# One-layer language-model tower on one core: the rounding of the FFN weights moves from VectorE pieces to small ScalarE ops spread over the attention loop

## The chip, the cores and the metric

The kernel runs on one core of one Trainium2 chip. The metric is device time in microseconds (us) from start to end of one execution, the median of several. The core has TensorE (PE, matmuls), VectorE (DVE), ScalarE (ACT), GpSimd (POOL) and SyncE (SP, transfers). They run their own instruction streams and meet at semaphores.

## What is computed

The reference, cut to its steps (B=2, S=2048, width 256, FFN width 768, 8 heads of 32):

```python
h = base_weight[x] + (lora_A[x] @ lora_B) * 2.0
n = layernorm(h)
q, k, v = n @ Wq.T, n @ Wk.T, n @ Wv.T                # per head
o = causal linear attention(q, k, v)                  # chunked scan over a running state
o = rmsnorm(o / max(|sum(q * cumsum(k))|, 1), norm_w)
h = h + o @ Wo.T
x = act_qdq(layernorm(h))                             # 16-bit fake quantisation, one scale per tensor
up   = act_qdq(x @ lpbq_dequant(w_up).T)
gate = act_qdq(x @ lpbq_dequant(w_gate).T)
...                                                   # sigmoid, products, each fake-quantised
h = h + act_qdq(gate * up) @ lpbq_dequant(w_down).T

def lpbq_dequant(w):                                  # the part that the change touches
    wb = w.reshape(O, I // 32, 32)
    s  = max(max(|wb|, axis=-1) / 7, 1e-12)           # one step for each block of 32
    wq = clip(round(wb / s), -8, 7) * s
```

## The kernel before

The tokens are cut into 32 tiles of 128 rows (`TILES`), in groups of four (`GT`). The first half of the program, some 290 us, is a software pipeline over the tiles: gather of the embedding rows, LayerNorm, Q/K/V, causal attention, the output projection, the second LayerNorm. `run_pipeline` gives each engine one function `iteration(g, u)`, called for tile number i = 4g + u. In iteration i an engine works on several tiles at once: on tile i+1 (first norm), i (projections), i-1 (scores), i-2 and i-3 (attention output), i-4 (second norm). Iterations -2 to 7 are written out (`FILL` = 8), 8 to 23 are a hardware loop over g with the four values of u written out, 24 to 31 are written out again (`TAIL` = 8), and five more drain the pipeline. In the hardware loop slices depend on g, so their addresses are worked out by the engine's sequencer. The second half is the FFN over all tiles, pass by pass.

The order on each engine is the order in the text of its function; nothing reorders it. Beside the tiles, the first half prepares the FFN weights. The three matrices lie in one buffer `ffn_nat` (in `xregion`), each 128 rows by 1536 columns, which is 48 blocks of 32 (`BLOCKS`). DVE does the whole work:

- largest absolute value of each block (L1053, `block_maxima`), a matrix per op, in iterations 0, 1 and 2; in iteration 2 also the matrix maxima (L1065), the steps (L1068) and their reciprocals (L1069) for all 144 blocks at once;
- times reciprocal (L1088, `times_step`), then rounding by adding and subtracting a large number (L1096, `to_integers`): whole matrices of 1536 columns in iterations 3, 4 and 5, and pieces of 384 columns in u = 0, 2, 3 of the hardware loop;
- matrix maxima picked (L937, L940) in iteration 3, powers of two for fp16 (L1025 to L1032) in iteration 4, and the steps times these powers (L1080);
- integers times step: nine pieces of 512 columns (L1088), one in each of iterations 24 to 30 and two in 31.

On DVE this work stands in `iteration` at one place, the line `if i in weight_steps`: behind the two masked score halves (L1215) and, where u is 1, behind `part_lora` (L973 to L981), and ahead of the sum of squares of tile i-2 (L1248, L1251), which POOL waits for to form `onorm`, and of the low part of the normed tile i+1 (L1165), for which PE waits with L1507 and the last part of K and V (L1527). ACT ends an iteration with the high part of the normed tile i+1 (`xn_hi`) and the copy `quant<-side_ps` of tile i-4; it begins the next one with the copies of K, V and Q, released by L1527. All its copies go through the helper at L675.

Behind the tiles PE turns the finished weights (L1481, iterations 32 to 34), ACT copies them out of PSUM as the fp16 high part and DVE takes the low part (L1175).

## Time and profile before

| | us |
|---|---|
| median of 3 runs (579.92 to 581.2) | 580.24 |
| the profiled execution | 581.03 |
| its span, first to last instruction | 578.9 |
| busy in the span: PE / DVE / ACT / POOL | 529.2 / 435.9 / 345.8 / 217.6 |

The span stands for one execution, which took 581.03 us: 2.1 us lie outside the span, and this execution is 0.8 us over the median. Busy shares are averages over stages with different limits, so the first half has to be read tile by tile. "Idle before" in a row is the time for which the engine stood still just ahead of it, with the instruction that released it.

### The profile page before, as it was taken

What the parts mean: (1) busy time and instruction counts of PE and PEld (TensorE: products, weight loads), DVE (VectorE), ACT (ScalarE), POOL (GpSimd) and SP (SyncE); (2) the same over time, 40 slices, a digit from 0 to 9 for tenths busy, and PEclk for the clock granted to TensorE, in tenths of its full rate; (3) what the DMA queues carried; (4) which work ended last, traced back from release to release, by engine and by line L of the source; (5) the groups of instructions that cost most, each with busy time, mean ns of one, the idle gap of its engine ahead of it and who ended that gap; (6) DMA issues with size and microseconds to landing.
All of it is one profiled execution on the core that took longest, in us unless ns stands there. A gap on an engine that the chain in (4) does not pass through costs nothing.

```text
span 578.9 us, 11744 instructions
## 1 busy us (share of the span) xinstructions
PE 529.2 (91%) x3943; PEld 351.2 (61%) x3943; DVE 435.9 (75%) x849; ACT 345.8 (60%) x586; POOL 217.6 (38%) x259
## 2 busy tenths in 40 slices
PE   3669899999999999998789999998898999999997
PEld 2347678787878787887534444443333444368886
DVE  7676888888888888887635446699999999925442
ACT  1424355555555554553435665899993977689870
POOL 6546577777777775444300000155552000000000
PEclk9988899999999999999979999999999999989999
DMA  3510111111111111000000000000000000023443
GB/s 100 179 32 20 29 37 32 38 37 37 37 37 37 37 39 29 29 20 19 19 11 0 1 0 0 0 0 1 0 1 1 0 1 0 0 74 109 158 133 108
DMA packets 18992, 20.85 MB, mean 36 GB/s; under 512 B 2704, under 2 KB 17680, under 8 KB 18960
## 3 DMA queue, kind: packets, MB, share of 16 engines
q1 hardware_dynamic: 16160, 16.01, 8.5%
q0 software_dynamic: 2560, 4.33, 2.9%
q8 instruction: 18, 0.29, 0.2%
q10 hardware_dynamic: 240, 0.10, 0.1%
q14 instruction: 14, 0.11, 0.1%
HBM read 12.04 MB, written 8.39 MB: 35 GB/s over the span
## 4 chain that ended last, share of the span: by engine, by line
PE 63%; DVE 16%; issue 10%; POOL 7%; ACT 3%; DVEq 0%; DMA 0%; POOLq 0%; ACTq 0%
PE side_ps L1633 6%; PE scores_ps L1567 4%; PE scores_ps L1701 3%; PE scores_ps L1706 3%; PE scores_ps L1702 3%; PE side_ps L1701 3%; PE side_ps L1706 3%; PE side_ps L1702 3%; POOL big L669 3%; PE side_ps L1678 2%; PE side_ps L1527 2%; PE side_ps L1585 2%; DVE big L1215 2%; PE side_ps L1789 2%; PE side_ps L1790 2%
## 5 line engine op out<-in xcount | busy, mean ns | idle before, releaser
L675 ACT ACTIVATE big<-side_ps 32x66 f32<-32x66 f32 (+4 forms) x265 | 81.0, 321 | 62.1 <-PE side_ps L1585 17.3
L675 ACT ACTIVATE quant<-big,scales 128x1536 int16<-128x1536 f32 (+3 forms) x52 | 75.6, 1463 | 13.2 <-DVE scales L958 13.2
L675 ACT ACTIVATE big<-side_ps,scales 128x256 f32<-128x256 f32 x96 | 38.9, 472 | 62.0 <-PE side_ps L1527 61.0
L637 POOL TENSOR_TENSOR onorm<-sumsq,minus_half 128x8 f32<-128x8 f32 x32 | 53.3, 1667 | 35.8 <-DVE sumsq L1251 35.8
L1633 PE MATMUL side_ps<-big 128*128 128x33 f32 x512 | 59.8, 272 | 0.0
L1633 PEld LDWEIGHTS side_ps<-big 128*128 128x128 f32 x512 | 59.7, 192 | 0.0
L1330 DVE TENSOR_REDUCE absmax<-big 128x1 f32<-128x1536 f32 (+1 forms) x32 | 55.9, 1749 | 2.5 <-DVE big L1390 1.6
L1215 DVE TENSOR_TENSOR big<-scores_ps,xregion 128x512 f32<-128x512 f32 x64 | 43.6, 681 | 1.6 <-PE scores_ps L1567 1.6
L1165 DVE SCALAR_TENSOR_TENSOR big<-side_ps,big 128x256 f16<-128x256 f32 x64 | 26.9, 420 | 17.5 <-ACT big L675 16.8
L1701 PE MATMUL scores_ps<-xregion,up_hi 128*128 (+1 forms) x96 | 36.5, 380 | 3.6 <-DVE up_absmax L1337 2.3
L662 POOL TENSOR_SCALAR gate_hi<-quant 128x512 f32<-128x512 int16 x15 | 9.3, 618 | 80.4 <-ACT quant L675 78.2
L615 POOL TENSOR_TENSOR rstd<-vareps,minus_half 128x2 f32<-128x2 f32 (+1 forms) x37 | 25.0, 675 | 38.5 <-DVE vareps L1152 38.3
L1701 PE MATMUL side_ps<-xregion,up_hi 128*128 (+1 forms) x96 | 36.5, 380 | 2.8 <-DVE up_absmax L1337 2.8
L675 ACT ACTIVATE xregion<-quant 128x1536 f16<-128x1536 int16 (+3 forms) x27 | 32.8, 1214 | 7.7 <-PE side_ps L1795 3.9
L1702 PE MATMUL scores_ps<-xregion,up_lo 128*128 (+1 forms) x96 | 36.4, 379 | 0.0
L1702 PE MATMUL side_ps<-xregion,up_lo 128*128 (+1 forms) x96 | 36.4, 379 | 0.0
L588 POOL DMA_INDIRECT big<-in_L_tok_lora_A,lora_slot x32 | 33.1, 1033 | 7.1 <-issue 6.0
L575 POOL DMA_INDIRECT big<-in_L_tok_base_weight,idx_slot x32 | 32.6, 1019 | 6.6 <-issue 6.3
L1405 DVE TENSOR_TENSOR xregion<-quant,xregion 128x1536 f16<-128x1536 int16 x16 | 15.3, 958 | 24.7 <-ACT xregion L675 24.7
L1135 DVE BATCH_NORM_STATS2 stats<-big 128x6 f32<-128x256 f32 (+1 forms) x64 | 27.3, 427 | 6.6
L1288 DVE TENSOR_TENSOR xregion<-quant,xregion 128x1024 f16<-128x1024 int16 (+1 forms) x8 | 5.5, 692 | 33.0 <-ACT xregion L675 33.0
L628 POOL TENSOR_TENSOR big<-big 128x264 f32<-128x264 f32 x32 | 24.3, 760 | 15.4 <-ACT big L675 8.5
(189 smaller groups left out, 1393.7 us busy)
## 6 DMA issues: line engine op xcount, KB each, us to landing
h_kept<-big SPq DMA_DIRECT2D x32, 128.0 KB
xregion<-h_kept SPq DMA_DIRECT2D x8, 512.0 KB, 4.0
out_h<-xregion SPq DMA_DIRECT2D x16, 256.0 KB, 2.3
xregion<-in_L_ffn_w_up SPq DMA_DIRECT2D x1, 768.0 KB, 4.8
xregion<-in_L_ffn_w_gate SPq DMA_DIRECT2D x1, 768.0 KB, 6.6
xregion<-in_L_ffn_w_down SPq DMA_DIRECT2D x1, 768.0 KB, 8.4
big<-in_L_tok_lora_A,lora_slot POOLq DMA_INDIRECT x32, 2.4
big<-in_L_tok_base_weight,idx_slot POOLq DMA_INDIRECT x32, 2.8
```

The source lines that it names most:

```text
L575: pool.indirect_dma_start(base_ring[:, n], None, base, bass.IndirectOffsetOnAxis(ap=idx_slot[:, n:n + 1], axis=0)).then_inc(gathered[n], 16)
L588: pool.indirect_dma_start(lora_ring[:, u], None, lora_a, bass.IndirectOffsetOnAxis(ap=lora_slot[:, u:u + 1], axis=0)).then_inc(lora_gather ...
L637: pool.tensor_tensor(onorm[:, c % 2], sumsq[:, c % 2], minus_half[:], ALU.pow).then_inc(onorm_ready, 1)
L675: return act.activation(dst, src, ACT.Copy, scale=scale)
L1135: dve.bn_stats(stats6[:, which], h_all[:, at(g * GT + c, 1), :].rearrange("p o d -> p (o d)")).then_inc(done, 1)
L1165: dve.scalar_tensor_tensor(out=parts[:, c % 2, 1], in0=turn_bank[:, 0:KD * P].rearrange("p (k n) -> p k n", k=KD), scalar=scale, in1=parts ...
L1215: dve.tensor_tensor(probs[:, (u - 1) % 2, r].rearrange("p r n t -> p r (n t)"), scores_ps[:, r, 0:NG * P], causal.rearrange("p (r n) -> p ...
L1330: dve.tensor_reduce(absmax[:, at(q * SLOTS + c, 1)], half_of(big, q, c), AX.X, ALU.max, apply_absolute_value=True).then_inc(done, 1)
L1633: last = pe.matmul(lo_bank[:, h * DV:(h + 1) * DV], probs[:, c % 2, h % HG, h // HG], v_ring[:, c % GT, h], start=False, stop=(h == H - 1) ...
L1701: pe.matmul(bank, hi[:, k, cols], xh[:, k, xs], start=(k == 0), stop=False)
L1702: pe.matmul(bank, lo[:, k, cols], xh[:, k, xs], start=False, stop=False)
L1706: last = pe.matmul(bank, hi[:, k, cols], xl[:, k, xs], start=False, stop=(k == KD - 1))
```

## The change

Rounding becomes the conversion to integers. ACT multiplies each block of 32 by its reciprocal step, given as a value per partition, and writes 32-bit integers in place: six blocks an iteration, from iteration 3 to 26 (24 pieces of 6 blocks, 144 small ACTIVATEs). DVE multiplies the integers by the steps in 24 pieces of 192 columns, one in each of iterations 8 to 31. Neither the pass of times reciprocal nor that of the rounding is left on DVE. The maxima are spread: matrix 0 in iteration 0, halves of matrix 1 in 2 and 3, halves of matrix 2 in 4 and 6; the steps of each matrix in iterations 2, 4 and 7. The matrix maxima are picked in iteration 24 and the powers of two made in 25. These no longer go into the steps; instead ACT's high copy takes them as a scale per partition and DVE's low part becomes a `scalar_tensor_tensor`.

```diff
+            def round_blocks(g, u):
+                k = u - ROUND_FROM
+                i = GT * g + k if fixed(g) else None
+                if i is not None and not 0 <= i < PIECES:
+                    return
+                if i == 0:
+                    act.wait_ge(block_steps_ready, 1)
+                elif i == FILL - 1 - ROUND_FROM:
+                    act.wait_ge(block_steps_ready, 3)
+                for b in range(PIECE):
+                    one = at(g * (GT * PIECE) + (k * PIECE + b), 1)
+                    last = copy(block_ints[:, one], blocks[:, one], rstep[:, one])
+                last.then_inc(ffn_w_rounded, 1)
...
-                    copy(w_part(n, 0), w_bank(n)).then_inc(ffn_w_hi, 1)
+                    copy(w_part(n, 0), w_bank(n), TO_F16[:, n // 3:n // 3 + 1]).then_inc(ffn_w_hi, 1)
...
                     copy(xn2_t[:, :, at((g * GT + c) * P, P)], two_blocks(turn_bank, KD)
                          ).then_inc(xn2_t_ready, 1)
+                round_blocks(g, u)
...
+            def times_step(g, u):
+                k = u - FILL
+                own = at(g * (GT * PIECE) + k * PIECE, PIECE)
+                dve.wait_ge(ffn_w_rounded, g * GT + (k + 1))
                 hold_on_constant(dve)
-                dve.tensor_tensor(blocks[:, at(first, n)], blocks[:, at(first, n)],
-                                  s[:, at(first, n)].unsqueeze(2).to_broadcast([P, n, QBLOCK]), ALU.mult
+                dve.tensor_tensor(blocks[:, own], block_ints[:, own],
+                                  step[:, own].unsqueeze(2).to_broadcast([P, PIECE, QBLOCK]), ALU.mult
                                   ).then_inc(ffn_w_pieces, 1)
...
-            weight_steps = {0: first_maxima, 1: second_maxima, 2: last_maxima, 3: pick_and_divide, 4: scales_and_round,
-                            5: lambda: times_step(rstep, BLOCKS, BLOCKS, 2)}
+            weight_steps = {0: first_maxima, 2: first_steps, 3: second_maxima, 4: second_steps, 6: third_maxima,
+                            7: lambda: block_steps(2), TILES - TAIL: pick_matrix_maxima,
+                            TILES - TAIL + 1: matrix_scales}
...
-                    dve.tensor_tensor(w_part(n, 1), w_bank(n), w_part(n, 0), ALU.subtract).then_inc(ffn_w_lo, 1)
+                    dve.scalar_tensor_tensor(out=w_part(n, 1), in0=w_bank(n), scalar=TO_F16[:, n // 3:n // 3 + 1],
+                                             in1=w_part(n, 0), op0=ALU.mult, op1=ALU.subtract
+                                             ).then_inc(ffn_w_lo, 1)
...
-                elif i is None:
-                    pieces_in_loop(g, u)
-                elif TILES - TAIL <= i < TILES:
-                    last_pieces(i)
+                if i is None or FILL <= i < TILES:
+                    times_step(g, u)
...
-                if i == 3:
+                if i == TILES - TAIL:
                     turn_maxima(3, spare_scores)
-                if i == 4:
+                if i == TILES - TAIL + 1:
                     spread_pick(3, spare_scores)
```

Three places show what moves. The first is DVE in iteration 2, from the second score half to the next tile's low part. Before (L1053 maxima, L1065 to L1069 steps of all 144 blocks):

```order
L1215 TENSOR_TENSOR big<-scores_ps,xregion 128x512
L1053 TENSOR_REDUCE big<-xregion 128x48
L1065 TENSOR_REDUCE maxima<-big 128x3
L1068 TENSOR_SCALAR big<-big 128x144
L1069 RECIPROCAL big<-big 128x144
L1248 TENSOR_SCALAR big<-big 128x8
L1251 TENSOR_REDUCE sumsq<-big 128x8
```

And now (the file's lines are shifted: L1216 is the score half, L1074 the maxima, L1078 to L1085 the steps, L1247 and L1250 the squares):

```order
L1216 TENSOR_TENSOR big<-scores_ps,xregion 128x512
L1078 TENSOR_REDUCE maxima<-big 128x1
L1084 TENSOR_SCALAR big<-big 128x48
L1085 RECIPROCAL big<-big 128x48
L1074 TENSOR_REDUCE big<-xregion 128x24
L1247 TENSOR_SCALAR big<-big 128x8
L1250 TENSOR_REDUCE sumsq<-big 128x8
```

The steps shrink from 144 columns to 48, and 24 block maxima stand behind them instead of 48 ahead of them.

The second is ACT in the hardware loop, from the squares of tile i-2 (L739) to the copies of K and V of the next iteration, released by L1527. Before:

```order
L739 ACTIVATE big<-side_ps 128x264
L675 ACTIVATE big<-side_ps 128x256
L675 ISA
L675 ACTIVATE quant<-side_ps 128x2x128
L675 ACTIVATE big<-side_ps,scales 128x256
L675 ACTIVATE big<-side_ps,scales 128x8x32
```

And now, L760 being the squares and L681 the copies; "ISA" is address work of the sequencer (the middle of the six blocks repeats):

```order
L681 ACTIVATE quant<-side_ps 128x2x128
L681 ISA x2
L681 ACTIVATE xregion<-xregion,big 128x32
L681 ISA x2
L681 ACTIVATE xregion<-xregion,big 128x32
L681 ISA x2
L681 ACTIVATE xregion<-xregion,big 128x32
L681 ISA x2
L681 ACTIVATE xregion<-xregion,big 128x32
```

Six block ops with two pieces of address work each come between the last copy of an iteration and the copies of K and V of the next.

The third is DVE in iteration 25, from the last op of `part_lora`. Before:

```order
L981 TENSOR_TENSOR big<-big 128x12x8
L1088 TENSOR_TENSOR xregion<-xregion,big 128x512
L1248 TENSOR_SCALAR big<-big 128x8
L1251 TENSOR_REDUCE sumsq<-big 128x8
L1165 SCALAR_TENSOR_TENSOR big<-side_ps,big 128x256
```

And now (L1003 is the last of `part_lora`):

```order
L1003 TENSOR_TENSOR big<-big 128x12x8
L1047 TENSOR_SCALAR scales<-scores_ps 128x3
L1049 TENSOR_SCALAR scales<-scales 128x3
L1050 TENSOR_SCALAR scales<-scales 128x3
L1051 TENSOR_SCALAR scales<-scales 128x3
L1053 TENSOR_SCALAR scales<-scales 128x3
L1054 TENSOR_SCALAR scales<-scales 128x3
L1120 TENSOR_TENSOR xregion<-xregion,big 128x192
L1247 TENSOR_SCALAR big<-big 128x8
```

The six small ops on the powers of two, which stood in iteration 4, come in ahead of the piece, and the piece shrinks from 512 columns to 192.

## Rows read from the trace of the kernel before

**Rows 1.** Busy time by stage: stretch, length, then engines, granted TensorE clock:

```profile
34.00:45.00 11.00, 9.23 (x75) 6.95 (x74) 7.14 (x15) 3.92 (x13) 4.02 (x5) 0.81 0.04 12
89.00:209.00 120.00, 118.32 (x1202) 96.21 (x1203) 105.91 (x303) 65.16 (x211) 87.14 (x101) 1.00 0.13 37
```

**Rows 2.** Timeline, DVE, iterations 1 to 5: start, duration, op [idle before]:

```profile
38.94 1.74 DVE L1053 TENSOR_REDUCE big<-xregion 128x48 f32<-128x1536 f32 x1
...
42.41 0.18 DVE L1248 TENSOR_SCALAR big<-big 128x8 f32<-128x8 f32 x1
...
50.35 0.27 DVE L937 TENSOR_REDUCE top<-scores_ps 3x1 f32<-3x128 f32 x1
...
52.46 0.15 DVE L1248 TENSOR_SCALAR big<-big 128x8 f32<-128x8 f32 x1
...
59.28 0.15 DVE L1025 TENSOR_SCALAR scales<-scores_ps 128x3 f32<-128x3 f32 x1
...
61.95 0.17 DVE L1248 TENSOR_SCALAR big<-big 128x8 f32<-128x8 f32 x1
...
70.42 1.75 DVE L1088 TENSOR_TENSOR xregion<-xregion,big 128x1536 f32<-128x1536 f32 x1
72.09 0.17 DVE L1248 TENSOR_SCALAR big<-big 128x8 f32<-128x8 f32 x1
```

**Rows 3.** Chain of work that ended last, iteration 1: start, us, what:

```profile
31.79 1.66 DVE big L1053
```

**Rows 4.** Timeline, ACT, iterations 1 and 5, the high part of the next tile:

```profile
31.09 0.38 ACT L675 ACTIVATE big<-side_ps 128x256 f16<-128x256 f32 x1 [1.34 <-PE side_ps L1662]
...
70.64 0.38 ACT L675 ACTIVATE quant<-side_ps 128x256 f32<-128x256 f32 x1
```

**Rows 5.** Timeline, ACT, K/V/Q copies that open iterations 13 to 16:

```profile
125.97 1.20 ACT L675 ACTIVATE big<-side_ps,scales 128x256 f32<-128x256 f32 x3 [1.45 <-PE side_ps L1527]
133.68 1.21 ACT L675 ACTIVATE big<-side_ps,scales 128x256 f32<-128x256 f32 x3 [1.93 <-PE side_ps L1527]
141.20 1.20 ACT L675 ACTIVATE big<-side_ps,scales 128x256 f32<-128x256 f32 x3 [1.66 <-PE side_ps L1527]
148.43 1.20 ACT L675 ACTIVATE big<-side_ps,scales 128x256 f32<-128x256 f32 x3 [1.45 <-PE side_ps L1527]
```

**Rows 6.** Timeline, ACT, FFN stage, two ops reading SBUF, back to back:

```profile
370.23 1.56 ACT L675 ACTIVATE quant<-big,scales 128x1536 int16<-128x1536 f32 x1
371.69 1.47 ACT L675 ACTIVATE big<-big 128x1536 int32<-128x1536 f32 x1
```

**Rows 7.** Groups by shape, first half: op, shapes, count | busy us, mean ns | idle:

```profile
L675 ACT ACTIVATE big<-side_ps 32x66 f32<-32x66 f32 x128 | 27.9, 218 | 13.8 <-PE side_ps L1626 12.6
...
L1041 DVE SCALAR_TENSOR_TENSOR xregion<-scores_ps,scales,xregion 128x512 f16<-128x512 f32 x3 | 2.1, 744 | 0.0
...
L1175 DVE TENSOR_TENSOR down_lo<-scores_ps,down_hi 128x512 f16<-128x512 f32 x3 | 1.9, 681 | 0.0
```

**Rows 8.** Timeline, POOL and DVE, iteration 10, around a piece in the loop:

```profile
108.31 0.76 POOL L628 TENSOR_TENSOR big<-big 128x264 f32<-128x264 f32 x1
...
108.63 0.87 DVE L1088 TENSOR_TENSOR xregion<-xregion,big  x1
...
109.42 0.16 DVE L1248 TENSOR_SCALAR big<-big 128x8 f32<-128x8 f32 x1
```

**Rows 9.** Timeline, DVE, iterations 25 and 31, the last pieces:

```profile
221.90 0.69 DVE L1088 TENSOR_TENSOR xregion<-xregion,big 128x512 f32<-128x512 f32 x1
222.50 0.17 DVE L1248 TENSOR_SCALAR big<-big 128x8 f32<-128x8 f32 x1
...
265.95 1.58 DVE L1088 TENSOR_TENSOR xregion<-xregion,big 128x512 f32<-128x512 f32 x2
267.45 0.17 DVE L1248 TENSOR_SCALAR big<-big 128x8 f32<-128x8 f32 x1
```

More of the change, by code:

```diff
@@ L1043, in low_attn_weights, with block_maxima, block_steps, first_steps @@
                                              ).then_inc(attn_w_lo, 1)
[L1045 to L1046 removed]
             def of(w, values):
[L1050 to L1053 removed]
+                return values[:, w * BLOCKS:(w + 1) * BLOCKS]
+            def block_maxima(w, part=0, parts=1):
+                n = BLOCKS // parts
+                own = slice(w * BLOCKS + part * n, w * BLOCKS + (part + 1) * n)
+                return dve.tensor_reduce(step[:, own], blocks[:, own], AX.X, ALU.max, apply_absolute_value=True)
+            def block_steps(w):
+                largest = dve.tensor_reduce(maxima[:, w:w + 1], of(w, step), AX.X, ALU.max)
+                if w == 2:
+                    largest.then_inc(maxima_ready, 1)
+                    dve.wait_ge(maxima_ready, 2)
+                else:
+                    link(largest)
+                link(dve.tensor_scalar(of(w, step), of(w, step), 1.0 / QMAX_W, MIN_SCALE, ALU.mult, ALU.max))
+                dve.reciprocal(of(w, rstep), of(w, step)).then_inc(block_steps_ready, 1)
             def first_maxima():
                 dve.wait_ge(ffn_w_loaded, 16 * 3)
[L1057 removed]
+                link(block_maxima(0))
+            def first_steps():
+                block_steps(0)
+                block_maxima(1, 0, 2)
             def second_maxima():
[L1060 to L1069 removed]
+                link(block_maxima(1, 1, 2))
+            def second_steps():
+                block_steps(1)
+                block_maxima(2, 0, 2)
+            def third_maxima():
+                link(block_maxima(2, 1, 2))
             def pick_matrix_maxima():
@@ L1078, in matrix_scales @@
                                    ffn_maxima_read))
-                for w in range(3):
-                    last = dve.tensor_scalar(of(w, fstep), of(w, step), TO_F16[:, w:w + 1], None, ALU.mult)
-                link(last)
-            def times_step(s, first, n, pieces):
-                if not fixed(pieces) or pieces:
-                    dve.wait_ge(ffn_w_pieces, pieces)
+            def times_step(g, u):
+                k = u - FILL
+                own = at(g * (GT * PIECE) + k * PIECE, PIECE)
+                dve.wait_ge(ffn_w_rounded, g * GT + (k + 1))
```

52 lines of the change are left out of this document (10 added, 42 removed).

## Prediction

> **What bounds the kernel now.** I read the busy time by stage first, then the chain of waits, then the timelines of DVE and ACT. In the hardware loop PE is busy 118.3 of 120.0 us at the full granted clock, DVE 105.9, ACT 65.2 [rows 1]. So in the middle of the first half there is nothing to win by taking work off DVE, and ACT looks as if it had room. In the fill it is the other way round: in the stretch from 34 to 45 us PE is busy 9.2 of 11.0 us at a granted clock of 0.81 [rows 1], and DVE's weight ops stand in the chain that ended last, the maxima of matrix 1 with 1.66 us in iteration 1 [rows 3]. The timeline shows why: iterations 2, 3, 4 and 5 each hold between the second score half and L1248 a block of weight work of 3.47, 2.11, 2.67 and 1.67 us (38.94 to 42.41, 50.35 to 52.46, 59.28 to 61.95, 70.42 to 72.09) [rows 2], and everything that the next iteration waits for, the squares' sum and the low part of the next tile, stands behind it. The fill is therefore where the change can pay, the loop is where it can cost.
>
> **Part 1, the fill (iterations 1 to 7, DVE).** Iteration 1 loses 1.66 us [rows 3]. ACT's high part of the next tile, which L1165 also waits for, is there at 31.09 + 0.38 = 31.47 [rows 4], before the maxima even start at 31.79, so nearly all is saved: 1.5. In iteration 2 the 3.47 us are 1.66 of maxima and 1.81 of steps for 144 columns. Steps of 48 columns lie between a third of that, 0.60, and all of it, 1.81; I take 0.83, nearer to the third, because even an op of 8 columns takes 0.15 to 0.18 [rows 2] and there are three. Half a matrix of maxima is 0.87 (half of 1.66 and a little fixed cost). So 1.70 stands where 3.47 stood; 1.8 less, of which I count 1.5, since ACT's squares of tile i-2 must also be there. Iteration 3: 2.11 becomes one half of maxima that is waited for, 0.95: 1.15 less. Iteration 4: 2.67 becomes 1.70: 0.95 less. Iteration 5: 1.67 becomes nothing; ACT's copy ends at 70.64 + 0.38 = 71.02 [rows 4], so L1165 can start a full microsecond before 72.1 and somewhat more than that is lost from the wait: 1.4 less. Sum of the savings: 6.5. Added are 0.95 in iteration 6 and 0.83 and a wait, 0.9, in iteration 7, which had no weight work. The loop shows how much DVE work PE covers (part 2, about 0.5 us), so 0.9 of the 1.85 is paid; the bounds are 0 and 1.85. The fill gives **-5.6**, between -6.5 and -2.8 (the low end if PE or ACT is late next in every one of these iterations and half is lost). The two small PE ops of the matrix maxima move from iterations 3 and 4 to 24 and 25 at the same price: 0. A shorter wait may also spare the lower clock; at 0.81 over 11 us that is worth at most 2 us [rows 1], which I leave to the range.
>
> **Part 2, the hardware loop, DVE.** From one opening of ACT to the next, iterations 13, 14 and 15 take 7.71, 7.52 and 7.23 us [rows 5]. Iteration 13 (u = 1) holds `part_lora` and no piece, 14 (u = 2) a piece of 384 columns, 15 (u = 3) a rounding piece; 7.23 is PE's own length. The piece of iteration 14 takes 0.79 from start to start (108.63 to 109.42 in iteration 10, the same code) [rows 8] and costs 0.29 over 7.23, so about 0.5 us of DVE work is covered by PE. A new piece of 192 columns: a piece of 512 takes 0.60 from start to start (221.90 to 222.50) [rows 9], one of 1536 takes 1.67 [rows 2], hence 1.04 ns a column, and 192 columns take 0.27. By that slope 384 would take 0.47 where 0.79 is seen; POOL's L628 runs from 108.31 to 109.07 over its start [rows 8], and I read the 0.32 as time held by it. The new piece starts at the same place, so it takes between 0.27 and 0.59, and I take 0.59 in u = 0, 2 and 3. Against the pieces of before that is 0.2 less in u = 2 (0.79 to 0.59), about nothing in u = 0 and 3, and 0.27 more in u = 1, where `part_lora` already goes beyond the cover and L628 is over. With 0.1 beyond the cover at one or two places: +0.15 a group of four, four groups, **+0.5**, between -0.8 and +3.6 (0.15 in each of 24 pieces).
>
> **Part 3, ACT, iterations 3 to 26.** Six block ops stand ahead of the copies of K and V. What is behind them in the queue is the whole next iteration, and PE's transposes of K wait for it. The gap is 1.45 to 1.93 us [rows 5]. Price of one op: the three copies of 256 columns with a scale per partition take 1.20 for three of 0.47, so 0.37 apart [rows 5]; an op of 1536 columns with such a scale is followed after 1.46 [rows 6]; that gives 0.86 ns a column and 0.17 for 32 columns. The other end is an op that doesn't overlap its neighbour: 1.56 less 1504 columns is 0.27 [rows 6], and the smallest ops of this kernel, 32x66, take 0.218 each without a scale [rows 7]. I take 0.20: six are 1.2 us, inside the smallest gap. **0**, between 0 and +0.2 an iteration. No row shows two pieces of address work ahead of so short an op; that is the open risk (rival A).
>
> The smallest ACT rows here, 0.218 us for 66 columns [rows 7], are nearly all fixed cost. The Trainium skill speaks against cutting work so fine: "VectorE: DVE Perf Modes", section on the TRN2 errata, says that an op reading SBUF pays a fixed latency each time and that many small tiles pay it each, and asks for 512 elements or more. "ScalarE: Activation LUTs", section "What ACT_TABLE_LOAD costs", puts the fixed part at 186 ns, 93 more for a scale held in memory, 0.833 ns a column and 93 ns of overlap; by that an estimate for one block op is 0.31 us long and 0.21 from the next, six take 1.37 us, and the sum would stay the same, since that too is less than the gap.
>
> **Part 4, the last eight tiles and the drain.** Iteration 25: the piece shrinks from 0.60 [rows 9] to 0.27, and six small ops come in ahead, each some 0.15 and a gap of 0.05 [rows 2], 1.2 together: +0.87. It holds `part_lora`, so it is beyond PE's cover like iteration 13: **+0.9**. Iteration 24 trades 0.60 for 0.27 and the pick of 0.4: 0. Iterations 26 to 30 lose 0.33 each, under PE's cover: 0, down to -1.6. Iteration 31: two pieces took 1.50 (265.95 to 267.45) [rows 9], now 0.27, 1.2 less, and the sum of squares that starts the last long waits comes earlier; ACT's squares are next and I count **-0.8**. In the drain nine low parts get a scalar: 744 ns for such an op against 681 without [rows 7], 0.06 each, **+0.5**; ACT's nine high copies get longer too, hidden while DVE is the later one, otherwise +0.8.
>
> **Sum.** -5.6 + 0.5 + 0 + 0.9 - 0.8 + 0.5 = -4.5. The profiled execution took 581.03 us, so 576.5; it is 0.8 over the median, so the forecast for the median is **575.7 us**.
>
> **Rivals.** (A) ACT becomes the bound of the loop, and the kernel is slower. If the sequencer's address work isn't hidden behind ops of 32 columns, six of them outlast the gap of 1.45 and what slack PE has behind the copies of K and V, at most 0.3. It cancels the gain of 4.5 from 4.5 / 24 = 0.19 an iteration, which is 1.94 us for six, 0.32 each; at 0.35 each it is 0.35 an iteration, +8.4: **584 us**. For it: twelve pieces of address work an iteration with no row to show their price. Against it: in the hardware loop ACT's one address-dependent copy shows no gap today, and six ops have to cost 60 % more than I take. Chance 0.12. The errata rule of the page named above would lead here as well, if the fixed latency came without overlap.
> (B) DVE's piece in every iteration costs 0.15: 24 x 0.15 = 3.6 in place of 0.5, **578.8** to 579.5 us. For it: the piece of 384 columns that is held by POOL. Against it: the pieces get smaller. Chance 0.10.
> (C) The fill gives half, because PE at the lower clock or ACT is late next: -2.8, **578.5 us**. For it: the clock of 0.81. Against it: the high parts are early in iterations 1 and 5. Chance 0.12.
> The forecast, 573.2 to 577.7, has 0.66.
>
> **Range and chances.** 573.0 to 580.2 leaves out A and a few hundredths below. Within 0.2 % (1.16 us, about what a measurement of this kernel can tell from no change) is 579.1 to 581.4: a part of B and of C, 0.11. Faster by more: 0.77. Slower by more: 0.12.
>
> **What would show it.** Right: in the changed profile iterations 1 to 5 are shorter by 1 to 1.5 us each, the loop's iterations stay at 7.2 to 7.7 us, ACT still stands idle for some 0.2 us or more ahead of the copies of K and V, and the block ops are 0.20 apart. Wrong: no idle time is left there and PE's transposes of K wait for ACT (A); the wait of PE's L1507 for DVE grows in u = 0, 2, 3 (B); the fill's iterations shorten by less than 0.7 each (C). A loop that gets shorter would say that PE's 7.23 is no floor.

## The result and the profile after

| | before | after |
|---|---|---|
| median, us | 580.31 (4 runs, 579.92 to 581.2) | 572.07 (4 runs, 571.63 to 573.21) |
| the profiled execution | 581.03 | 573.21 |
| its span | 578.9 | 571.4 |
| busy PE / DVE / ACT / POOL | 529.2 / 435.9 / 345.8 / 217.6 | 522.9 / 430.2 / 376.7 / 217.1 |

The ratio is 0.9849, with a 95% interval of 0.9817 to 0.988: the kernel is faster by 8.2 us, and the time lies 0.9 us below the low end of the predicted range. The direction was right, the size was too small. Five more executions of the changed kernel, run later beside other kernels, had a median of 573.11 (against 580.3 for the kernel before), 0.1 us inside the range. The miss is small, and two sets of executions of one kernel can differ by 1 us.

PE's line L1526 (L1527 before), the last part of K and V, runs once per tile with two matmuls, so the starts of the first of them measure the length of each iteration. Worked out from those starts in the two timelines, in us:

| stretch | before | after | difference |
|---|---|---|---|
| iterations 0 to 7 (from 21.8) | 66.48 | 57.29 | -9.2 |
| iterations 8 to 23, hardware loop | 119.31 | 120.77 | +1.5 |
| iterations 24 to 30 | 53.49 | 53.36 | -0.1 |
| iteration 31 and the drain, to the first FFN scale (L980, before L958) | 33.87 | 33.12 | -0.75 |
| FFN gate stage, to its next scale | 71.90 | 73.01 | +1.1 |
| all that follows | | | 0 |

The page after, busy time by engine:

```profile
PE 522.9 (92%) x3943; PEld 347.3 (61%) x3943; DVE 430.2 (75%) x854; ACT 376.7 (66%) x730; POOL 217.1 (38%) x259
```

The trace after, busy time by stage (stretch, length, then each engine's busy time in the order PE, PEld, DVE, ACT, POOL, the granted TensorE clock, DMA). The first two lines answer to [rows 1]:

```profile
34.00:45.00 11.00, 10.50 (x115) 9.02 (x108) 8.16 (x21) 5.81 (x21) 7.56 (x9) 1.00 0.08 18
79.04:199.81 120.77, 117.35 (x1185) 95.63 (x1184) 105.98 (x305) 84.55 (x305) 87.92 (x101) 1.00 0.13 36
286.29:359.30 73.01, 70.05 (x311) 29.79 (x309) 35.70 (x36) 42.09 (x37) 0.00 (x0) 0.98 0.00 0
```

Two readings. From 34 to 45 us PE was busy 9.23 us at a granted clock of 0.81 before; now it is busy 10.50 at 1.00. So the stretch gained more than DVE's time: it also gained speed of PE. In the loop ACT has 20 us more work than before and DVE's total is unchanged, yet the stretch is 1.5 us longer. The experiments take these two apart.

The fill, iteration by iteration, in us (the third line is the first experiment, the kernel before with its clock kept up):

```
iteration              0     1     2     3     4     5     6     7
before              5.10  7.17  9.53 10.04  9.50 10.14  7.64  7.36
after               5.26  5.47  6.75  7.53  8.44  7.77  8.13  7.94
before, kept warm   5.28  6.94  8.17  8.74  9.51  9.44  7.64  7.36
```

The trace after, timeline of DVE in iteration 2, where [rows 2] had 3.47 us between the second score half and L1248: start, duration, op [idle before]:

```profile
35.40 0.69 DVE L1216 TENSOR_TENSOR big<-scores_ps,xregion 128x512 f32<-128x512 f32 x1
36.00 0.19 DVE L1078 TENSOR_REDUCE maxima<-big 128x1 f32<-128x48 f32 x1
36.23 0.19 DVE L1084 TENSOR_SCALAR big<-big 128x48 f32<-128x48 f32 x1
36.45 0.45 DVE L1085 RECIPROCAL big<-big 128x48 f32<-128x48 f32 x1
36.82 0.90 DVE L1074 TENSOR_REDUCE big<-xregion 128x24 f32<-128x768 f32 x1
37.95 0.17 DVE L1247 TENSOR_SCALAR big<-big 128x8 f32<-128x8 f32 x1 [0.23 <-ACT big L760]
```

The steps of 48 columns take 36.00 to 36.82, that is 0.82 (0.83 was taken), and the half maxima 0.90 (0.87). L1247 then waits 0.23 for ACT's squares: the next engine is late by that little, as the prediction had allowed.

### The profile page after: what moved, and what is told of

It reads as the page before. It is cut to its first block, busy times and chain, and to the rows that moved or that the text cites. A ratio compares the mean times of both kernels' runs of the same rounds, so it can differ in the third digit from the quotient of the medians.

```text
span 571.4 us, 12108 instructions
## 1 busy us (share of the span) xinstructions
PE 522.9 (92%) x3943; PEld 347.3 (61%) x3943; DVE 430.2 (75%) x854; ACT 376.7 (66%) x730; POOL 217.1 (38%) x259
## 4 chain that ended last, share of the span: by engine, by line
PE 63%; DVE 15%; issue 10%; POOL 7%; ACT 4%; DVEq 1%; DMA 0%; POOLq 0%; ACTq 0%
PE side_ps L1632 7%; PE scores_ps L1566 3%; PE scores_ps L1700 3%; PE scores_ps L1705 3%; PE scores_ps L1701 3%; PE side_ps L1700 3%; PE side_ps L1701 3%; PE side_ps L1705 3%; POOL big L675 3%; PE side_ps L1677 2%; PE side_ps L1526 2%; PE side_ps L1584 2%; PE side_ps L1789 2%; PE side_ps L1617 2%; PE side_ps L1788 2%
## 5 line engine op out<-in xcount | busy, mean ns | idle before, releaser
L681 ACT ACTIVATE big<-side_ps 32x66 f32<-32x66 f32 (+4 forms) x265 | 81.1, 320 | 58.7 <-PE side_ps L1584 15.6
L681 ACT ACTIVATE quant<-big,scales 128x1536 int16<-128x1536 f32 (+3 forms) x52 | 75.7, 1464 | 13.2 <-DVE scales L980 13.2
L681 ACT ACTIVATE big<-side_ps,scales 128x256 f32<-128x256 f32 x96 | 38.6, 472 | 26.4 <-PE side_ps L1526 25.7
L1216 DVE TENSOR_TENSOR big<-scores_ps,xregion 128x512 f32<-128x512 f32 x64 | 43.6, 682 | 0.6 <-PE scores_ps L1566 0.6
L681 ACT ACTIVATE xregion<-quant 128x1536 f16<-128x1536 int16 (+3 forms) x27 | 32.8, 1215 | 7.7 <-PE side_ps L1794 3.9
L681 ACT ACTIVATE xregion<-xregion,big (+1 forms) x144 | 33.0, 317 | 0.1
```

Of the source, the lines that this page charges most:

```text
L681: return act.activation(dst, src, ACT.Copy, scale=scale)
L1216: dve.tensor_tensor(probs[:, (u - 1) % 2, r].rearrange("p r n t -> p r (n t)"), scores_ps[:, r, 0:NG * P], causal.rearrange("p (r n) -> p ...
```

## Experiments on the fill: VectorE's time and TensorE's clock

PE's timeline shows what PE did before its granted clock fell. The trace before, PE's waits in iteration 2, and then the stretch that follows in windows of 1 us (the number after POOL is the granted clock):

```profile
30.62 0.44 PE L1662 MATMUL side_ps<-ident,big 128*128 128x128 f32 x2 [1.39 <-DVE big L1159]
31.53 0.39 PE L1522 MATMUL side_ps<-xregion,big 128*128 128x512 f16 x1 [0.47 <-ACT big L675]
33.89 0.37 PE L1507 MATMUL side_ps<-xregion,big 96*128 96x256 bf16 x1 [1.32 <-DVE big L1165]
```

```profile
33.00:34.00 1.00, 0.11 (x1) 0.14 (x2) 0.79 (x2) 0.00 (x0) 0.80 (x2) 0.77 0.00 0
34.00:35.00 1.00, 1.00 (x4) 0.39 (x3) 0.53 (x2) 0.00 (x0) 0.00 (x0) 0.50 0.07 4
35.00:36.00 1.00, 1.00 (x12) 1.00 (x11) 0.65 (x3) 0.84 (x2) 0.12 (x1) 0.50 0.00 0
36.00:37.00 1.00, 1.00 (x16) 0.80 (x18) 0.00 (x0) 0.47 (x1) 0.81 (x2) 0.52 0.00 0
```

PE stood for 1.39, 0.47 and 1.32 us, and then ran at the lower of its two levels (0.50, 1.2 GHz) for some 3 us. The same level stands from 43.8 to 47.2 and from 64.3 to 67.7. The waits for the low part that end iterations 2 to 5, from the same timeline:

```profile
43.48 0.27 PE L1507 MATMUL side_ps<-xregion,big 96*128 96x256 bf16 x1 [1.27 <-DVE big L1165]
53.51 0.27 PE L1507 MATMUL side_ps<-xregion,big 96*128 96x256 bf16 x1 [1.30 <-DVE big L1165]
63.02 0.27 PE L1507 MATMUL side_ps<-xregion,big 96*128 96x256 bf16 x1 [2.01 <-DVE big L1165]
73.15 0.27 PE L1507 MATMUL side_ps<-xregion,big 96*128 96x256 bf16 x1 [1.31 <-DVE big L1165]
```

So each of the three slow stretches follows such a wait, but not each wait has one: behind those of 1.30 us at 53.51 and 1.31 us at 73.15 the clock stayed at 1.00. After the change the wait for the low part in front of the first stretch is gone (1.23 and 0.48 are left at 30.58 and 31.50) and the clock is 1.00 from 24 to 76 us.

**Keeping the clock up in the kernel before.** PE gets 12 matmuls that nobody reads, ahead of the wait for the low part in iterations 2 to 6; DVE's work stays:

```diff
+                    if fixed(g) and 2 <= GT * g + c <= 6:
+                        keep_warm(12, scores_ps[:, 1, NG * P:], wq_t[:, 0, 0, 0:P], wkv_t[:, 0, 0, 0:256])
                     tile_wait(pe, xn_lo_ready, g, c)
```

> The kernel before, with nothing changed on DVE or ACT; PE only gets twelve more small matmuls of 256 columns in each of iterations 2 to 6, where it waits for the low part of the tile. They write a spare part of a score bank that nobody reads. Theory 1 (the clock): in the kernel before the granted clock falls to 1.2 GHz three times in the fill (33.8 to 37, 43.9 to 47.8, 64.6 to 67.5 us), each time behind a wait of PE of 1.3 us or more; filled waits keep it at 2.4 GHz, and the fill gets 2.5 to 4 us shorter although DVE does as much as before: 576.5 to 578.5 us. Theory 2 (only DVE's work counts, the waits behind it are what a shorter block of work gives back): the fill stays as long, 580 to 581 us, or a little longer by the added matmuls.

Measured: the fill takes 63.08 us in place of 66.48, -3.4, and everything behind it is as long as before to 0.1 us up to the end of the loop. The trace of this kernel, busy time by windows:

```profile
33.00:34.00 1.00, 0.99 (x10) 0.67 (x9) 0.77 (x2) 0.00 (x0) 0.78 (x2) 1.00 0.02 4
34.00:35.00 1.00, 1.00 (x14) 0.76 (x13) 0.65 (x2) 0.39 (x2) 0.00 (x0) 1.00 0.07 4
```

So in the profiled executions 3.4 of the fill's 9.2 us are clock; the other 5.8 are what the change gives at full clock. The median says less: 579.0 (10 runs, 577.49 to 581.5) against 580.26 (19 runs, 577.51 to 584.33), ratio 0.9985 with 0.9964 to 1.0006, which reaches no change. The profiled execution of the kernel before is a common one: nine of the 19 have its mean clock of 0.982 and take 580.02 to 581.25 us. Here four of ten take 577.49 to 577.61 at 0.991 to 0.993. The clock falls in other places too (at 283.7 us in the trace of this kernel) and not in every execution alike; that this is what blurs the median is likely and not shown.

**One wait put back into the kernel after.** Iteration 1 gets a pass of maxima over a whole matrix again:

```diff
-            weight_steps = {0: first_maxima, 2: first_steps, ...
+            weight_steps = {0: first_maxima, 1: lambda: link(block_maxima(1)), 2: first_steps, ...
```

> The changed kernel with one DVE op put back: the maxima of a whole matrix (128x1536) in iteration 1, waited for. It costs DVE 1.7 us in front of the low part of the next tile. Theory 1 (the clock): PE stands still for about 1.4 us again, the granted clock falls in iteration 2, and the kernel loses more than the op: 2.4 to 3.2 us. Theory 2 (DVE's work alone): 1.4 to 1.7 us.

Measured: 576.3 us (10 runs, 575.56 to 580.28), ratio 0.9939 (0.9916 to 0.9962), 4.2 more than the kernel after, or 3.2 more than its second set. That is at or above the upper end of the 2.4 to 3.2 us expected for the clock, and well above the 1.7 of DVE's work alone; in the trace the fill is 3.2 us longer. Iteration 1 is 1.70 longer (7.17), and iteration 2 is 1.50 longer (8.25) although nothing in it was changed. The trace of this kernel, PE's wait and the windows behind it:

```profile
33.98 0.37 PE L1506 MATMUL side_ps<-xregion,big 96*128 96x256 bf16 x1 [1.45 <-DVE big L1164]
```

```profile
33.00:34.00 1.00, 0.02 (x1) 0.05 (x2) 0.85 (x2) 0.00 (x0) 0.77 (x2) 0.97 0.00 0
34.00:35.00 1.00, 1.00 (x3) 0.39 (x4) 0.43 (x2) 0.00 (x0) 0.00 (x0) 0.50 0.12 4
```

A DVE op of 1.75 us in this trace (1.66 in [rows 3]) costs 1.70 where it stands and nearly as much again in the next iteration, since PE comes out of the wait at the lower clock.

**Keeping the clock up in the kernel after.** Eight matmuls that nobody reads in iterations 0 and 1, and three ahead of the wait for the low part in iterations 4 to 7:

```diff
+                    if fixed(g) and 4 <= GT * g + c <= 7:
+                        keep_warm(3, scores_ps[:, 1, NG * P:], wq_t[:, 0, 0, 0:P], wkv_t[:, 0, 0, 0:256])
...
+                    if fixed(g) and 0 <= GT * g + u <= 1:
+                        tile_wait(pe, k_t_ready, g, u)
+                        keep_warm(8, kv_bank[:, 0:256], wq_t[:, 0, 0, 0:P], wkv_t[:, 0, 0, 0:256])
```

> The changed kernel with dummy matmuls on PE in the fill: eight ahead of the turning of the normed tile in iterations 0 and 1, three ahead of the low part's wait in iterations 4 to 7. In the profile of the changed kernel the granted clock stays at 2.4 GHz in the fill anyway, but in those of the kernels with one or with nine block ops it falls once, in iteration 2, which has the same instructions in all three. Theory: the fall is near its edge there; with the waits filled it doesn't come, and the time is that of the changed kernel or 0 to 0.8 us lower, with less spread. Rival: the added matmuls stand in front of needed ones and cost 0.3 to 1 us.

Measured: 572.55 us (6 runs, 572.21 to 572.75), ratio 0.9866 (0.9842 to 0.9891). The scatter is the smallest of all kernels here, as expected, and the median isn't lower than the kernel after's 572.07, where 0 to 0.8 us less were expected: iteration 0 pays 0.72 (5.98) for the matmuls. The change itself had already raised the clock: six of nine executions of the kernel after have a mean clock of 0.992 or more, against four of 19 of the kernel before. It doesn't do so each time. Nine of the traces, of the kernel after and of kernels made from it, have its very code up to the end of iteration 2, and in four of them the clock fell at 31 to 36 us. For two of these the code is the same to the end of the fill (no piece in u = 1; twelve matmuls ahead of the FFN), and their fill is 1.7 us longer. The waits ahead, 1.18 and 0.48 us in the first of them against 1.23 and 0.48 in the kernel after, don't tell these executions apart.

## Experiments on the loop: ScalarE's block ops and VectorE's pieces

The trace after, timeline of ACT where iteration 13 opens; [rows 5] had an idle time of 1.45 us there and up to 1.93 in its neighbours:

```profile
115.86 1.37 ACT L681 ACTIVATE xregion<-xregion,big  x6
117.39 1.20 ACT L681 ACTIVATE big<-side_ps,scales 128x256 f32<-128x256 f32 x3 [0.16 <-PE side_ps L1526]
119.08 0.83 ACT L681 ACTIVATE big<-side_ps 128x256 f32<-128x256 f32 x3 [0.49 <-PE side_ps L1584]
```

```profile
L681 ACT ACTIVATE xregion<-xregion,big (+1 forms) x144 | 33.0, 317 | 0.1
```

Six block ops last 1.37 us from the first start to the last end, one is 317 ns long, hence 0.21 from start to start; I had taken 0.20. The figures of the Trainium skill's "ScalarE: Activation LUTs", section "What ACT_TABLE_LOAD costs", gave an estimate of 0.31 and 0.21, and of 1.37 for six: the trace agrees on all three. The idle time left ahead of the K/V/Q copies is 0.16 here and 0.16 to 0.21 in the openings of u = 0, 1 and 3 (0.29 once, in iteration 8), and 1.04 to 1.19 in that of u = 2; some 0.2 or more was forecast.

**One block op in place of six.** This kernel leaves out the rounding: the one op writes floats in place of integers, the other five blocks stay as they are, and DVE multiplies the floats that stand there:

```diff
-                for b in range(PIECE):
+                for b in range(1):
                     one = at(g * (GT * PIECE) + (k * PIECE + b), 1)
-                    last = copy(block_ints[:, one], blocks[:, one], rstep[:, one])
+                    last = copy(blocks[:, one], blocks[:, one], rstep[:, one])
...
-                dve.tensor_tensor(blocks[:, own], block_ints[:, own],
+                dve.tensor_tensor(blocks[:, own], blocks[:, own],
```

> The changed kernel with one block op on ACT in an iteration instead of six; the other blocks aren't rounded, and DVE multiplies the values as they are, so the output isn't the reference's. If ACT's six ops cost the loop something (its idle time ahead of the copies of K and V is down to 0.16 to 0.19 us in the shortest iterations), the loop's 16 iterations get shorter by more than 1 us in sum. If they lie wholly in ACT's idle time, as I take it, the loop stays within 0.4 us and the time within 0.6 us of the changed kernel; the 1.46 us that the loop lost are then DVE's.

Measured: 572.13 us (4 runs, 571.77 to 574.58), ratio 0.9863 (0.9847 to 0.988), and a loop of 120.76 against 120.77. ACT's extra 20 us cost the loop nothing.

**Nine block ops**, three more of 32 columns per iteration:

```diff
                 last.then_inc(ffn_w_rounded, 1)
+                for b in range(3):
+                    copy(down_hi[:, b, 0:64].bitcast(I32), ident[:, b * QBLOCK:(b + 1) * QBLOCK], minus_half[:, 0:1])
```

> The changed kernel with three more small ACT ops of 32 columns behind the six in iterations 3 to 26 (they write scratch). Three are 0.63 us at the 0.21 us between starts that the trace shows. Theory: ACT is at its edge. Of the 0.63 some 0.2 is idle time and up to 0.3 slack behind the copies of K and V, so 0.1 to 0.4 an iteration come through in the iterations with the short gap, 2 to 7 us in all. Rival: ACT still has room, and the time stays within 0.6 us.

Measured: 574.68 us (4 runs, 574.41 to 575.19), ratio 0.991 (0.9893 to 0.9927). The trace of this kernel, timeline of ACT at the same opening:

```profile
117.95 1.37 ACT L681 ACTIVATE xregion<-xregion,big  x6
119.22 0.73 ACT L681 ACTIVATE down_hi<-ident,minus_half 128x32 int32<-128x32 f32 x3
119.86 1.18 ACT L681 ACTIVATE big<-side_ps,scales 128x256 f32<-128x256 f32 x3
121.20 0.96 ACT L681 ACTIVATE big<-side_ps 128x256 f32<-128x256 f32 x3 [0.17 <-PE side_ps L1586]
```

The idle time of 0.16 ahead of the K/V/Q copies is gone, and the one behind them shrank from 0.49 to 0.17: that wait was the second cushion, 0.32. The loop is only 0.55 longer (121.32): some 0.12 more in most iterations of u = 0 and 3, nothing in u = 2, and 0.11 less in three of the four of u = 1. In the profiled execution the fill is 2.0 longer: iteration 1 by 0.61, iteration 2, with the clock at 0.50 from 32 us on, by 1.0, iteration 4 by 0.3. The first two are the clock's: they lie ahead of the first added op, and the kernel with no piece in u = 1, whose fill has no added op, is 0.72 and 0.89 longer in them in its trace, with the same fall at 31.7 us. That leaves some 0.3 for the ops in the fill. So of the 2.6 us in the median, where 2 to 7 were expected of the ops, the trace gives them about 1. The changed kernel stands with its six ops close to the edge, and on the right side of it.

What then makes the loop 1.5 us longer? By u: 7.34, 8.22, 7.32 and 7.23 us in the first group after, 7.45, 8.22, 7.33 and 7.22 in the third; before, 7.25, 7.59, 7.53, 7.23 and 7.45, 7.71, 7.53, 7.23. u = 1 grew by 0.40 to 0.63, u = 0 by some 0.1 in two groups of four, and u = 2 lost 0.2. The trace after, timeline of DVE in iteration 13 (u = 1) and 11 (u = 3); the latter answers to [rows 8]:

```profile
122.95 0.26 DVE L1003 TENSOR_TENSOR big<-big 128x96 f32 x1
123.37 0.36 DVE L1120 TENSOR_TENSOR xregion<-xregion,big  x1 [0.16 <-issue]
123.65 0.17 DVE L1247 TENSOR_SCALAR big<-big 128x8 f32<-128x8 f32 x1
```

```profile
107.36 0.67 DVE L1120 TENSOR_TENSOR xregion<-xregion,big  x1
107.94 0.16 DVE L1247 TENSOR_SCALAR big<-big 128x8 f32<-128x8 f32 x1
```

In u = 3 the piece takes 0.58 from start to start, as forecast (0.59). In u = 1 it takes 0.28, as forecast (0.27), but it also starts late: from L1003 to the next op are 0.42 us, where the same two places in the trace before are 0.18 apart (131.65 to 131.83). The idle time of 0.16 ends with "issue", so nothing that the profile shows held DVE. Together 0.52 in place of 0.27.

The late start belongs to the hardware loop. In a kernel further down, which makes the scales in iterations 30 and 31, the same piece stands behind the same four short ops in iteration 25, which is written out, so that its slice is fixed. The trace of the kernel with the scales in 30 and 31, timeline of DVE:

```profile
213.80 0.25 DVE L1003 TENSOR_TENSOR big<-big 128x96 bf16<-128x96 f32 x1
213.97 0.35 DVE L1120 TENSOR_TENSOR xregion<-xregion,big 128x192 f32<-128x192 int32 x1
214.24 0.17 DVE L1246 TENSOR_SCALAR big<-big 128x8 f32<-128x8 f32 x1
```

Here the piece starts 0.17 behind L1003, without an idle time; in the loop of the same trace it is 0.42 with 0.16 idle, in all four groups. So what costs 0.25 in the loop is the sequencer's address work for the piece, or something else that only the loop's copy of the code has.

**No piece in u = 1**: 18 pieces of eight blocks in u = 0, 2 and 3:

```diff
-                k = u - FILL
-                own = at(g * (GT * PIECE) + k * PIECE, PIECE)
-                dve.wait_ge(ffn_w_rounded, g * GT + (k + 1))
+                if u == 1:
+                    return
+                j = (0, 0, 1, 2)[u]
+                n = 8
+                own = at(g * (3 * n) + (j - 3 * FILL // GT) * n, n)
+                dve.wait_ge(ffn_w_rounded, g * GT + (j + 2 - FILL))
...
```

> The changed kernel with DVE's 24 pieces of six blocks cut into 18 of eight: one in u = 0, 2 and 3 of every group and none in u = 1, where part_lora stands. Theory: what the loop lost is this one place; iterations with u = 1 take 8.22 us against 7.71 before. Without the piece they come back to 7.7, and the 64 columns more in the other pieces (0.07 us each) are covered or cost 0.05 each: 0.3 to 0.5 us a group, over six groups 1.8 to 2.8 us less than the changed kernel. Rival: the wait moves to the other three iterations, and the time stays within 0.6 us.

Measured: 570.91 us (7 runs, 570.58 to 574.27), ratio 0.9839 (0.9814 to 0.9865). The trace of this kernel, the loop by busy time:

```profile
80.72:200.46 119.74, 118.11 (x1186) 95.58 (x1185) 105.37 (x301) 84.77 (x305) 87.06 (x101) 1.00 0.13 36
```

The loop is 1.0 shorter: u = 1 is back at 7.71 (7.65 once), 2.0 in four groups, and the larger pieces take mostly 0.07 in each of the other twelve iterations (0.27 once). The median is 1.2 us lower where 1.8 to 2.8 were expected. So the piece in u = 1 is more than the whole of the loop's 1.5 us; u = 2, with its smaller piece, had given 0.8 against it. This is the lowest median of all kernels here, but its interval overlaps that of the kernel after.

## Experiments on the last tiles and the start of the FFN

**The step of the scales from iterations 24 and 25 to 30 and 31**, where it stands at the end of the iteration; PE's wait for the turned weights is made to include it:

```diff
-                            7: lambda: block_steps(2), TILES - TAIL: pick_matrix_maxima,
-                            TILES - TAIL + 1: matrix_scales}
+                            7: lambda: block_steps(2), TILES - 2: pick_matrix_maxima}
...
                     norm_stats(g, c, 1, stats2_done, meanvar2_done)
+                if i == TILES - 1:
+                    matrix_scales()
```

> The changed kernel with the pick of the matrix maxima in iteration 30 and the six small ops on the powers of two at the end of iteration 31, where DVE waits for POOL, instead of in iterations 24 and 25. Iteration 25 takes 9.25 us in the changed kernel against 8.37 before. Theory: the six ops are wholly on the path there and wholly hidden in the new place: 1.0 to 1.3 us less than the changed kernel. Rival: in the new place they hold up the drain, whose chain also runs through DVE, and nothing is won.

Measured: 571.88 us (6 runs, 571.07 to 576.74), ratio 0.9885 (0.9842 to 0.9927). The median is 0.2 us lower where 1.0 to 1.3 were expected, but it hides two groups: three executions take 571.07 to 571.11, two take 576.7 at mean clocks of 0.98; no trace shows where the latter lost 5 us. Iteration 25 falls from 9.25 to 7.94: 1.31 for six ops that take 1.2 from start to start, so none of it was under cover there, as the prediction had said. In the trace of this kernel iteration 31 begins 1.4 us earlier, but the first FFN scale is only 0.3 earlier (285.98 against 286.29): PE waits 1.71 us for the powers of two in the iteration behind, and 0.8 of the 1.4 are gone at the next turning (268.81 against 269.43) with the clock at 1.00; at 0.50 from 279 to 282 us most of the rest goes:

```profile
259.74 0.73 PE L1567 MATMUL scores_ps<-big 32*128 32x128 f32 x16 [1.71 <-DVE scales L1047]
```

**Twelve in place of six matmuls that nobody reads ahead of the FFN**, against the lower clock at 290 to 294 us, which is the +1.1 us of the gate stage. That stage lasts 71.3 us in the eight traces of the kernel after and its variants whose clock is full there, and 73.0 in the four where it falls; in the kernel before it is 71.9, with the clock at 0.50 from 293 to 300 us, partly ahead of the stage:

```diff
-            keep_warm(6, kv_bank, gate_hi[:, 0, 0:P], gate_hi[:, 0, 0:GW])
+            keep_warm(12, kv_bank, gate_hi[:, 0, 0:P], gate_hi[:, 0, 0:GW])
```

> The changed kernel with twelve instead of six dummy matmuls of 512 columns on PE ahead of the last wait before the FFN. In the profile of the changed kernel PE stands still for 1.33 us there, and the granted clock is at 1.2 GHz from 290.3 to 293.9 us, into the first FFN matmuls. Theory: with the wait filled it stays at 2.4 GHz and the executions that had the fall lose it: 0.5 to 1.3 us less, where the profiled execution is 1.1 us over the lowest. Rival: the fall comes from the waits further ahead, and it stays, or the added matmuls come too late and delay the FFN by up to 0.3 us.

Measured: 573.74 us (6 runs, 571.65 to 574.03), ratio 0.9875 (0.9848 to 0.9902). The trace of this kernel, busy time by windows:

```profile
280.00:285.00 5.00, 4.07 (x20) 3.46 (x20) 2.17 (x8) 1.69 (x4) 0.56 (x1) 0.66 0.08 26
288.00:294.00 6.00, 5.63 (x25) 2.25 (x26) 3.26 (x7) 2.59 (x4) 0.00 (x0) 1.00 0.01 3
```

The lower clock isn't at the FFN's start any more, but in the last waits ahead of it, in code that the edit doesn't touch. The gate stage is back at 71.3 us, but nothing is gained: 0.5 to 1.3 us less were expected, and the median is higher than in either set of the kernel after. In the trace the drain is 0.8 us longer, and the fill 1.7, by the fall at 31 to 36 us told above.

**The two gains together**, pieces of eight and the scales in 30 and 31, and the same with eight matmuls that nobody reads in iteration 1:

> The changed kernel with two edits together: VectorE's pieces of eight blocks in the iterations u = 0, 2 and 3 and none in u = 1, and the step of the scales in iterations 30 and 31 instead of 24 and 25. In their own profiles the first took 1.0 us from the loop, and the second 0.21 from iteration 24, 1.31 from iteration 25 and 0.13 from iteration 26 against about 0.2 more at the end. If the path through these iterations is what sets the end, the two add up: 572.1 - 1.0 - 1.4 = 569.7 us, between 569.2 and 570.6. Rival: what is taken away ahead of the FFN comes back at its start, because the granted clock falls there; then about 571. If the clock falls in iteration 2 as well, an execution is 1.3 to 1.5 us longer, and the median may stand at 571 for that reason alone.

> The same as the run before it, with eight matmuls of 256 columns that nobody reads in iteration 1, ahead of PE's wait for the normalised tile. If the scatter between executions comes from the lower clock of iteration 2, these keep it at full speed there at no cost to the path, since PE waits in that place: a median no higher than without them and less scatter, 569.2 to 570.2. If they delay the turning of the tile as eight of them did in iteration 0 in an earlier run (0.7 us), the iteration is up to 0.7 us longer and the median up to 0.7 higher, with less scatter still.

Measured: 572.04 us (5 runs, 571.69 to 572.38), ratio 0.9854 (0.9823 to 0.9886), and 572.64 (6 runs, 569.84 to 575.98), ratio 0.9861 (0.9821 to 0.9901). The gains don't add up; 569.2 to 570.6 was expected of the first. In the first of the two traces iteration 31 begins 2.4 us earlier than in the kernel after, but the turning of the tile that stood at 269.43 stands at 269.45. The wait of 1.71 us alone took 0.8 in the kernel with the scales in 30 and 31; here the lower clock behind it is added. Between the two places, timeline of PE and then the windows:

```profile
258.70 0.73 PE L1570 MATMUL scores_ps<-big 32*128 32x128 f32 x16 [1.71 <-DVE scales L1047]
```

```profile
259.00:260.00 1.00, 1.00 (x18) 0.50 (x13) 0.89 (x5) 0.00 (x0) 0.00 (x0) 0.75 0.00 0
260.00:262.00 2.00, 2.00 (x9) 1.71 (x8) 0.40 (x2) 0.38 (x1) 0.55 (x1) 0.50 0.00 0
262.00:263.00 1.00, 1.00 (x8) 1.00 (x6) 1.00 (x4) 0.06 (x1) 0.00 (x0) 0.54 0.00 0
```

**The two gains together, with the scales ahead of VectorE's wait for ACT in iteration 31**, so that PE doesn't wait for them, and the kernel after once more beside it:

```diff
                 norm_variances(g, u)
+                if i == TILES - 1:
+                    tile_wait(dve, scores_done, g, u - 1)
+                    matrix_scales()
```

> As the two edits together, but with the powers of two ahead of VectorE's wait for ACT in iteration 31, where it stood idle for 1.38 us, instead of at the iteration's end. In the trace of the two edits together PE waited 1.71 us for the powers of two (the row ends in <-DVE scales L1047) and its granted clock was at the lower level for 3.5 us right after, so that the 2.4 us gained by then were gone at the turning of the next tile. If that wait is what gave them back, this kernel keeps them: 572.0 - 2.0 = 570 us, between 569.0 and 570.7, with the full clock at 258 to 263 us. Rival: the gain is lost behind the loop for another reason (the wait for the last o_lo, 1.0 us in the changed kernel, grows by as much): the median stays at 571.5 to 572.

> The changed kernel itself, for more runs of it beside the others: 571.6 to 573.2 us as it ran before, median near 572.1. Where its granted clock falls can differ between executions, by 1 to 2 us.

Measured: 572.06 us (5 runs, 570.25 to 573.06), ratio 0.9848 (0.9827 to 0.9868), and for the kernel after 573.11 (5 runs, 571.96 to 573.52), ratio 0.9868 (0.9849 to 0.9886). The median is next to what the rival gave (571.5 to 572), not in the 569.0 to 570.7 expected. In the trace the wait for the scales is gone, and at 267.46 the kernel is 2.0 us ahead. Then, after the wait of 1.69 us that the kernel after has at this place as well, PE runs at the lower clock for nearly 7 us, to 276, and the next turning (277.24 in the kernel after) is 0.6 late. The trace of this kernel, timeline of PE and windows:

```profile
267.46 0.44 PE L1612 MATMUL side_ps<-ident,big 128*128 128x128 f32 x2 [1.69 <-DVE big L1188]
```

```profile
269.00:270.00 1.00, 1.00 (x8) 1.00 (x7) 0.10 (x1) 0.71 (x4) 0.18 (x1) 0.57 0.06 16
270.00:275.00 5.00, 5.00 (x25) 4.63 (x26) 1.92 (x6) 1.46 (x3) 2.21 (x2) 0.50 0.04 13
```

So the theory that the wait for the scales gave the gain back holds for one place only; with it gone the drain takes its share in another. Why the clock falls at 259, at 269 or at 280, behind waits of 1.7, 1.7 and 1.3 us, stays open: none of these runs tells it apart.

## Why the prediction was too small

**The clock was the step that failed.** "A shorter wait may also spare the lower clock; at 0.81 over 11 us that is worth at most 2 us [rows 1], which I leave to the range" entered the sum with 0 and was worth -3.4 in the profiled execution. It was mis-sized twice: the window of [rows 1] held the first of the three stretches at 0.50 and only the beginning of the second, and the third, at 64.3 to 67.7, lay outside. With -3.4 in place of 0 the forecast of the median would have been 572.3; measured were 572.07. That the two agree to 0.2 us is luck: the other terms gave 0.7 more than forecast, the gate stage's clock took 1.1 back in the profiled execution, and the second set's median is 573.11. The term's place was wrong as well: each of the three stretches followed a wait that the change was going to shorten, so its price, read from the windows, belonged in the sum and not in the range. The medians bear the size out less well than the traces do, as the first experiment shows.

**Fill, DVE: right.** Against the kernel before at full clock iterations 1 to 5 are shorter by 1.47, 1.42, 1.21, 1.07 and 1.67 us; I had 1.5, 1.5, 1.15, 0.95 and 1.4. Iterations 6 and 7 are longer by 0.49 and 0.58, 1.07 against 0.9. Sum -5.8 against -5.6. Seen in the two profiles alone the iterations lost up to 2.8 us, more than the "1 to 1.5 each" that was to show the step right; what goes beyond the differences at full clock was the clock.

**Loop, DVE: +1.5 against +0.5**, inside its bounds of -0.8 to +3.6. The pieces in u = 0, 2 and 3 cost what was forecast. The term for u = 1 was the mis-sized one, 0.52 of DVE work in place of 0.27, and all of it counted, since DVE is the late engine there: "+0.15 a group" was +0.37.

**ACT: 0, right**, with 0.21 apart for a block op against 0.20. The one and the nine block ops bound it from both sides. Rival A is refuted by the price of an op and by the loop with one block op; its other number held, PE had 0.32 behind the copies where I had put at most 0.3. With the idle 0.16 that is a margin of 0.48 an iteration, and three more ops of 0.64 together were late by 0.12 in two iterations of four. The Trainium skill's rule against small ops, "VectorE: DVE Perf Modes", section on the TRN2 errata, gave no cost here: each of ACT's 144 ops of 32 columns is nearly all fixed cost, 0.21 us, and they lie beside other work.

**Last tiles and drain.** Iteration 25: +0.88 (8.37 to 9.25) against +0.9. Iteration 31: from L1526 to the next tile's L1186, 8.77 to 7.97, -0.8 as forecast. Iterations 26 to 30 gave 1.1 together, where 0 was taken and "down to -1.6" allowed. Low parts: +0.18 for each matrix, as forecast. The rest of this stretch's -0.75 isn't taken apart. Groups by shape after, answering to [rows 7]:

```profile
L1174 DVE SCALAR_TENSOR_TENSOR down_lo<-scores_ps,scales,down_hi 128x512 f16<-128x512 f32 x3 | 2.1, 741 | 0.0
```

**The rest of the account.** All stretches ahead of the gate stage, without the fill's clock, give -5.8 + 1.5 - 0.1 - 0.75 = -5.2 by the profiles, against -4.5 forecast. The executions with the highest granted clock bear it out: 577.51 us at a mean clock of 0.996 is the fastest of 19 of the kernel before, 571.63 at 0.997 the fastest of the kernel after: 5.9 apart. The median of before lies 2 to 3 us above its fastest execution and has a mean clock of 0.982.

## What to carry over

Where a change shortens waits of PE, look at the granted clock in windows of 1 us behind each of them, over the whole stage, and put the loss into the sum: a wait that goes can take its slow stretch along (3.4 us here on top of 5.8). Read the stretch itself and not only the wait: of the five waits for the low part of 1.3 to 2.0 us each here, three had one behind them. A small op with an address that depends on the loop is cheap on an engine with an idle gap (144 on ACT at no cost to the loop) and dear behind a row of short ops on the engine that is late (0.52 where the data take 0.27). When a few us are left and most of them sit in waits of a serial drain, gains made ahead of it may not arrive: three versions that were 2 to 2.4 us ahead at its start ended, by their medians, within 1.1 us of the changed kernel.

## What the runs showed that I had not expected

- One DVE op of 1.7 us cost 1.70 + 1.50 us, the second part one iteration later, through the clock.
- The same instructions at the same place ran at full clock in one kernel's profiled execution and at half in another's (31 to 36 us, for one; also 269 to 275, 279 to 285 and 290 to 294 us), so one profiled execution doesn't settle a difference of 1 to 2 us.
- Matmuls that nobody reads moved the lower clock to another place (290 to 281 us) or made the times agree within 0.6 us (572.21 to 572.75), and in neither case lowered the median.
- Three ACT ops of 32 columns more per iteration, 0.64 us, lengthened the loop by 0.03 us an iteration on average: two idle times in a row took up most of them, 0.16 and 0.32 of 0.49.
